# Expert layers: two of the early gathers of token vectors stay in the shared expert's part, the third moves to the routed part

### What does this kernel compute?

```python
scores = jax.nn.sigmoid(x @ gate_w.T) + bias
topk_w, topk_idx = jax.lax.top_k(scores, TOPK)          # 4 of 16 experts
topk_w = topk_w / (jnp.sum(topk_w, axis=-1, keepdims=True) + 1e-20)
cw = jnp.sum(jax.nn.one_hot(topk_idx, E, dtype=x.dtype) * topk_w[..., None], axis=1)
g = jnp.einsum('th,eih->eti', x, Wg)
u = jnp.einsum('th,eih->eti', x, Wu)
z = jax.nn.silu(g) * u
zw = z * cw.T[:, :, None]
out = jnp.einsum('eti,ehi->th', zw, Wd)
out = out + jax.nn.silu(x @ Sg.T) * (x @ Su.T) @ Sd.T   # the shared expert
```

### What does the change do?

The first part issues gathers 0 and 1. Gather 2 is issued by GpSimd's program in the routed part, where gathers 3 to 7 follow it as before. Buffers, counts and all other instructions stay.

```diff
+FIRST_ROWS = 2
...
                 pool.wait_ge(rows_ready, 16 * 4)
                 pool.wait_ge(token_done, 1)
-                for n in range(IN_XN):
+                for n in range(FIRST_ROWS):
                     pool.indirect_dma_start(xn_half[:, n * ROW:(n + 1) * ROW], None, xn_rows, bass.IndirectOffsetOnAxis(
                         ap=token_of[:, n:n + 1].bitcast(U32), axis=0)).then_inc(gathered[0][n], 16)
...
             for b in range(-AHEAD, NB + 3):
                 n = b + AHEAD
-                if there(n) and n >= IN_XN:
+                if there(n) and n >= FIRST_ROWS:
                     if n >= RING:
                         pool.wait_ge(z_done, n - RING + 1)
                     pool.indirect_dma_start(rows[n % RING][:, :], None, xn_rows, bass.IndirectOffsetOnAxis(
```

### Where does the old version spend its time?

The page is one execution under the profiler, slowest core; times in us unless marked ns, Lnnn a source line. Parts: engine busy times, 40 slices in busy tenths (PEclk is TensorE's granted clock), DMA queues, the critical chain, the costliest instruction groups (busy, mean ns, idle before and its releaser), DMA issues. The chain is left out here.

```text
span 1229.0 us, 20053 instructions
## 1 busy us (share of the span) xinstructions
PE 1090.6 (89%) x5654; PEld 713.4 (58%) x5655; DVE 905.0 (74%) x1780; ACT 704.6 (57%) x1223; POOL 533.2 (43%) x524
## 2 busy tenths in 40 slices
PE   5979999999297899999998897999999929878598
PEld 4857777777184233333335685777777715466454
DVE  5978888888577888888843687888888855535632
ACT  4158887887243277777773315888788714324152
POOL 4336666665556133332221433666666552130200
PEclk9989999999697699999999898999999968989799
DMA  9377899864817212222000466789965470000001
GB/s 347 135 251 178 236 238 262 208 106 64 221 39 180 34 22 35 47 42 34 9 1 2 176 236 244 183 238 281 270 139 106 65 218 1 0 1 1 0 1 69
DMA packets 61655, 151.14 MB, mean 123 GB/s; under 512 B 11072, under 2 KB 15872, under 8 KB 57088
## 3 DMA queue, kind: packets, MB, share of 16 engines
q1 hardware_dynamic: 38064, 95.77, 23.8%
q0 software_dynamic: 21056, 50.07, 20.9%
q10 hardware_dynamic: 2448, 4.26, 0.9%
HBM read 104.89 MB, written 44.97 MB: 122 GB/s over the span
## 5 line engine op out<-in xcount | busy, mean ns | idle before, releaser
L829 POOL DMA_INDIRECT moe_acc_rows<-xn,moe_token_of x94 | 206.7, 2199 | 147.2 <-ACT xn L934 134.6
L989 DVE TENSOR_TENSOR moe_w_lo<-moe_raw,moe_w_hi 128x1536 fp32r<-128x1536 f32 x92 | 161.8, 1759 | 59.4 <-ACT moe_w_hi L923 59.2
L2063 ACT ACTIVATE causal_prob<-causal_sc 128x512 f32<-128x512 f32 (+3 forms) x384 | 165.6, 492 | 60.8 <-PE causal_sc L1969 58.7
L923 ACT CAST moe_w_hi<-moe_raw 128x1536 fp32r x92 | 135.7, 1475 | 75.9 <-issue 75.0
L853 PE MATMUL moe_gu<-moe_w_hi,xt_hi 128*128 128x512 f32 x282 | 149.5, 530 | 0.6 <-DVE moe_w_lo L989 0.6
L1950 PE MATMUL causal_mx<-ks,causal_qs 96*128 96x512 bf16 (+3 forms) x384 | 130.5, 353 | 11.5 <-PEq L1559 6.4
L1969 PE MATMUL causal_sc<-causal_qs,ks 99*128 99x512 bf16 (+3 forms) x384 | 120.5, 333 | 3.9 <-ACT causal_prob L2063 1.8
L853 PE MATMUL moe_gu<-moe_w_hi,xt_lo 128*128 128x512 f32 x282 | 111.7, 396 | 0.0
L853 PE MATMUL moe_gu<-moe_w_lo,xt_hi 128*128 128x512 f32 x282 | 110.7, 393 | 0.0
L1901 POOL TENSOR_SCALAR_AFFINE_SELECT causal_prob<-causal_prob 128x512 f32<-128x512 f32 x64 | 40.7, 636 | 155.7 <-ACT causal_prob L2063 155.7
L845 PE MATMUL moe_gu<-moe_raw,xn 128*128 x188 | 98.0, 603 | 1.6 <-DVE xn L965 1.6
(11 more groups left out here) (323 smaller groups left out, 2683.3 us busy)
## 6 DMA issues: line engine op xcount, KB each, us to landing
moe_raw<-in_w_gu SPq DMA_DIRECT2D x34, 1024.0 KB, 6.2
moe_raw<-in_w_down SPq DMA_DIRECT2D x34, 512.0 KB, 8.3
causal_qs<-causal_parts SPq DMA_DIRECT2D x48, 128.0 KB, 3.8
moe_acc_rows<-moe_zeros SPq DMA_DIRECT2D x2, 2304.0 KB, 16.8
moe_acc_rows<-x SPq DMA_DIRECT2D x18, 256.0 KB, 2.8
moe_xn_rows<-xn SPq DMA_DIRECT2D x2, 2048.0 KB, 10.3
x<-moe_acc_rows SPq DMA_DIRECT2D x16, 256.0 KB, 6.6
xn<-moe_acc_rows ACTq DMA_DIRECT2D x16, 256.0 KB, 7.3
```

The lines of the kernel that those rows point to most:

```text
L829: pool.indirect_dma_start(acc_rows[a], bass.IndirectOffsetOnAxis(ap=token_of[:, b - 3:b - 2].bitcast(U32), axis=0), out_rows[(b - 3) % OUT ...
L923: nc.scalar.copy(w_hi[1 - s][:, :, :], raw[:, bass.ds(at + SPLIT_AT, GU_COLS - SPLIT_AT)].rearrange("p (k n) -> p k n", k=SPLIT)).then_inc ...
L989: nc.vector.tensor_tensor(w_lo[1 - s][:, :, :], raw[:, bass.ds(at + SPLIT_AT, GU_COLS - SPLIT_AT)].rearrange("p (k n) -> p k n", k=SPLIT), ...
L2063: nc.scalar.activation(prob[u % PROBS][:, h, o:CH], sc[(u * QPK + h) % BANKS][:, o:CH], ACT.Exp, scale=SCALE).then_inc(exp_done, 1)
```

### How long did it take before?

| what | before |
|---|---|
| median of three runs | 1235.2 us |
| profiled execution, its own time | 1230.77 us |
| its span in the profile | 1229.0 us |
| TensorE busy, share of the span | 89% |
| VectorE, ScalarE, GpSimd busy | 74%, 57%, 43% |
| granted TensorE clock, mean | 0.938 |
| first expert layer: the three early gathers start at | 64.16, 65.89, 67.18 us |
| first expert layer: GpSimd's first gather of the routed part starts at | 73.68 us |
| second expert layer: the three early gathers start at | 741.12, 742.84, 744.10 us |
| second expert layer: GpSimd's first gather of the routed part starts at | 750.56 us |

### What did the forecast say?

It took GpSimd's drain, waiting for gathers to land, to hold the barrier where TensorE idles. Two layers at 2.2 us give 4.4 us, less 0.2 us for stalls: a gain of 4.2 us, time 1231.0 us, range 1228.5 to 1234.0 us.

### Faster or slower?

Run time stayed within half a per cent, down by 0.39%.

With the change the kernel takes 1228.28 us (median of nine runs, 1225.63 to 1231.15). The kernel before, run beside it, takes 1232.53 us (median of nine, 1231.32 to 1237.27). The ratio is 0.9961, with a 95% interval of 0.9949 to 0.9972: faster by 0.39%, some 4.8 us (3.5 to 6.3). That ratio is of the means of the nine runs, 1228.46 and 1233.32 us; the medians lie 4.25 us apart. The profiled execution took 1228.28 us, with a span of 1226.5 us against 1229.0 before; its busy times are those of before within 0.3% (TensorE 1090.9 us, VectorE 906.4, ScalarE 704.5, GpSimd 532.0).

A forecast was written before the change was run, and what follows sets the result against it.

The forecast's parts named there:

- The cause: Barrier between shared and routed part: GpSimd's drain waits for issued gathers to land; one fewer opens it 2.2 us earlier.
- The direction: Whole kernel: faster by over 0.3% at chance 0.54, within 0.3% at 0.41, slower at 0.05.
- the earlier start carries on whole, but for 0.2 us: Routed part, both expert layers: the barrier's shift reaches the layer's end, 4.4 us less 0.2 us.
- small stalls: Allowance after the earlier barrier, 0.2 us in all, taken off the 4.4 us gain.
- the base of the time: Time of the kernel before, 1235.2 us, from which the 4.2 us gain was subtracted.
- The place of the third gather: GpSimd's first work of the routed part: landed by 77 us, about 1.7 us ahead of block 2's transposes.
- The weight loads behind it: SyncE's two further loads, waiting for the third gather, start some 3 us later, for experts many blocks on.
- The feared late gather: Routed part: third gather lands late, stalls of some 4 us a layer, 1239 us; chance of slower 0.05.

### Why was the prediction right in its cause and wrong in its time?

**The cause was right.** The prediction said that GpSimd's drain at the end of the shared part waits until the gathers it issued have landed, and that it alone holds the barrier. In the first expert layer the end of the drain, less the issue of the last early gather, is 5.6 us with three gathers (72.75 less 67.18), 4.5 us with two (69.27 less 64.73) and 4.3 us with one (67.22 less 62.92); before the change the third, second and first gather landed 5.5, 4.6 and 4.3 us after their issue. In all three the drain ended 0.5 us after the last packet of these gathers. With no early gather the drain took 0.04 us. This is the main cause of the measured gain: with one gather fewer under the drain, TensorE restarts 2.34 us earlier, counted from the write of the token list (which says whose rows the gathers fetch), in the first expert layer (7.71 us instead of 10.05) and 1.87 us in the second (8.02 instead of 9.89), 4.21 us together. The prediction had 2.2 us for each, 4.4 us; the second layer gave less, as its drain ended 5.0 us after the issue of the second gather, where the prediction took 4.6. The later start of the two weight loads is not the cause: with these loads put back to the barrier the kernel still took 0.9973 of the time before (0.9960 to 0.9986).

**The direction was right; that the size fits is partly luck.** Forecast was a gain of 4.2 us, a ratio of 0.9966; measured was 0.9961 (0.9949 to 0.9972). But by the first scatters, where GpSimd first writes a finished block back, the two expert layers stand only 2.94 us earlier, and the rest of the measured gain has no explanation here.

**The step that failed: the earlier start carries on whole, but for 0.2 us.** The prediction let the shift at the barrier "carry to the end of the layer" and allowed 0.2 us for small stalls; that term should have been 1.28 us. The opening of the routed part, from TensorE's restart to the transposes of block 2 (the third block of gathered rows), grew by 0.49 and 0.79 us in the two layers. It was no wait for a gather, and no longer way to the first product: that came 2.92 us after the restart before and after, and 2.59 and 2.46 us in the second layer. After the earlier restart more of the first products run at the lower clock level, at 0.43 us from one to the next instead of 0.23 us. With twelve products that nobody reads, which kept TensorE busy until the barrier, the clock stayed at full, and the opening fell from 8.35 and 7.99 us to 5.95 and 5.52 us. The prediction did not look at the granted clock of this stretch, though the trace had it: 0.56 and 0.59 before the change.

**The other term that failed is the base of the time, and with it the range.** The prediction subtracted its gain from 1235.2 us, the median of three runs. Six further runs of the same kernel took 1231.32 to 1233.40 us, and 25 others 1230.07 to 1234.49 us with a median of 1232.84 us: the first median lies above all of them. From 1232.53 us, the median of nine, the same 4.2 us lead to 1228.3 us; from 1235.2 us they led to 1231.0 us, and the measured 1228.28 us fell 0.2 us below the range, which began at 1228.5 us. It is the base, 2.7 us too high, and not the stalls that put the time outside: stalls of the right size would have made the forecast still later.

**The place of the third gather was safer than thought.** It was expected by 77 us on the time axis before the change, 14.0 us after the token list, with 1.7 us to spare; it landed within 11.7 us of the list, and TensorE, which took it up at 16.0 us, did not wait for it. The weight loads behind it were said to start some 3 us later; counted from the token list they start 1.5 us later in the first layer and 1.9 us in the second. The feared late gather showed only when a second one was moved: with one gather left ahead of the barrier TensorE waited 3.49 us for the next, and the time was 0.9980 of before (0.9969 to 0.9990).

**What stays open.** By the two first scatters the change gains 2.94 us (4.21 less 1.28, rounded), and the timed runs say 3.5 to 6.3 us. Three of the nine runs before are the early ones around 1235 us; against the mean of 25 other runs of that kernel (1232.63 us) the mean gain is 4.2 us. The two profiled executions differ by 2.5 us, but that holds 1.15 us from ahead of the first changed instruction, 0.6 us lost again between the two expert layers (of 1.86 us at the first layer's first scatter, 1.26 us are left at the second token list), and about 1 us lost behind the last scatter, where the granted clock from 1036 to 1096 us is 0.89 after and was 0.91 from 1040 to 1100 us before. One profile of each cannot tell such differences from chance, and no run here explains the remaining half microsecond or more. Why TensorE's clock came back later after the earlier restart is not shown either; shown is that with TensorE kept busy it did not fall.

### What carries over to other kernels?

At a barrier, look which engine's drain ends last and what that engine has under way: a gather that GpSimd issued ahead of the barrier cost its landing there (in these kernels the drain ended 4.3 to 5.6 us after the last issue), not only its issue. Keep ahead of the barrier those transfers that the next part needs at once (here two: three opened the barrier later, with one TensorE waited for the next), and move those that have time to spare behind it. And when an idle time of TensorE is shortened, read the granted clock of the work behind it before the whole of it is counted as gain.

### What did the runs show of the hardware?

The same drain was short or long by what was under way: GpSimd's took 0.04 us with no gather, 4.5 to 4.6 us with one, 6.0 to 6.5 us with two and 7.8 to 8.0 us with three. TensorE's took 8 to 13 ns, but 2.5 to 2.7 us where twelve products had just been issued ahead of it. The Trainium skill, page "VectorE: DVE Perf Modes", section "The DRAIN you can't avoid", says that the boilerplate drains of a program's preamble and postamble take a constant of about 12 ns on all five engines. The drains here belong to a barrier inside the kernel: TensorE's and ScalarE's (8 to 14 ns) are near that figure where nothing was under way; VectorE's (17 to 69 ns), SyncE's (122 ns) and GpSimd's (up to 7.95 us) are longer.

Each early gather moves 128 rows of 528 numbers and, in the kernel before, landed 4.3 to 5.5 us after its issue, with the DMA engines 0.85 to 1.03 busy from 66 to 70 us. More than half of the time passed before any data moved: with one early gather its first packet started 2.6 us after the issue, its last ended 1.2 us later, and the drain 0.5 us after that. The Trainium skill, page "DMA: Bandwidth & Descriptors", section "Anatomy of one DMA — SWDGE (gpsimd) path", says that a DMA's semaphore is raised only once its last byte is confirmed in its target, and fits the whole as about 2.0 us plus the bytes at 436 GB/s. By that page one of these gathers, 270 KB, would take an estimated 2.6 us; the landings traced here are 1.7 to 2.9 us longer.

Unexpected was the size of the clock's effect. Twelve products that nobody reads, run in each expert layer while TensorE would have stood idle, held the granted clock at 1.00 and shortened the two openings together from 16.34 to 11.47 us. The levels seen are 0.50 and 1.00 of full; the slices with values between (0.53, 0.74, 0.85) are those in which the level changed. The Trainium skill, page "TensorE: Matmul & The Clock Gate", Part 1, has the same two levels, 1.2 and 2.4 GHz, and this trace agrees.
